# A decoder layer on one core: projection weights loaded together, and a mask probe split into halves

## The diff under test

`wnat` moves into a region that the keys take later and has room for the weights of all eight pairs. The first pair's weights are loaded as before, the second pair's behind the small tensors, and those of the other six in three pieces, each behind one context load. The loads inside the loop of image stores are gone; the ones rows of even batches and the key image of batch 0 now wait until the last weights are transposed, and the key image's two loads stand together, later than before. A mask tile is probed in two halves, one in batch 0 and one in batch 1 of a pair, each ahead of the rounding of the next pair's queries or keys, where before the whole tile was probed at the end of a pair. In the last pair four half probes end the four batches, where before two whole ones ended batches 0 and 2. GpSimd's second store of padding rows moves from the second to the third probe.

```diff
--- before.py
+++ after.py
@@ -211,7 +211,6 @@
         var_eps = sb("var_eps", [128, NT])
         std = sb("std", [128, NT])
         rstd = sb("rstd", [128, NT])
-        wnat = sb("wnat", [128, 3, D])
         wT = sb("wT", [128, 3 * 128])
         woT = sb("woT", [128, D])
         bproj_bc = sb("bproj_bc", [128, D])
@@ -229,7 +228,7 @@
         nrest = sb("nrest", [128, 2, 8])
         nparts = sb("nparts", [128, 2, 24], BF16)
         nmT = sb("nmT", [24, 2, 128], BF16)
-        mask_hi = sb("mask_hi", [128, 8])
+        mask_hi = sb("mask_hi", [128, 2 * NT])
         mask_any = sb("mask_any", [128, 1])
         mask_flag = sb("mask_flag", [1, 1])
         warm = sb("warm", [128, 1])
@@ -301,6 +300,7 @@
         kstack = region_k[:, :].bitcast(BF16).rearrange("p (u h k) -> p u h k", u=2, h=HP)
         kparts = region_k[:, 4 * S2:7 * S2].bitcast(BF16).rearrange("p (u i k) -> p u i k", u=2, i=3)
 
+        wnat = region_k[:, 0:HP * 3 * D].rearrange("p (h c d) -> p h c d", h=HP, c=3)
         raw_2 = region_k[:, 7 * S2:7 * S2 + KFULL * D].rearrange("p (t d) -> p t d", t=KFULL)
         raw_3 = region_b[:, 0:KFULL * D].rearrange("p (t d) -> p t d", t=KFULL)
         assert KFULL * D <= S2
@@ -388,7 +388,7 @@
         small_loaded = sem("small_loaded")
         wproj_loaded = sem("wproj_loaded")
         ctx_loaded = [sem(f"ctx_loaded_{k}") for k in range(B)]
-        wnat_loaded = sem("wnat_loaded")
+        wnat_loaded = [sem("wnat_loaded_0"), sem("wnat_loaded_1"), sem("wnat_loaded_later")]
         mask_loaded = [sem("mask_loaded_0"), sem("mask_loaded_1")]
         keys_loaded = [sem("keys_loaded_even"), sem("keys_loaded_odd")]
         ones_loaded = sem("ones_loaded")
@@ -502,7 +502,7 @@
 
         x_tiles = x.rearrange("b (t p) d -> p (b t) d", p=128)
         out_tiles = out.rearrange("b (t p) d -> p (b t) d", p=128)
-        w_rows = w_qkv.rearrange("(c e) d -> e c d", c=3)
+        w_rows = w_qkv.rearrange("(c h e) d -> e h c d", c=3, h=HP)
         mask_tiles = mask.rearrange("b a (t p) k -> (b a) t p k", p=128)
         CTX_ORDER = (0, 2, 3, 1)
         ctx_home = ((raw_0, raw_0[:, KFULL, :]), (raw_2, tail_2), (raw_3, tail_3), (v_next, v_next[:, KFULL, :]))
@@ -552,7 +552,7 @@
         @block.sync
         def _(sp):
             sp.dma_start(x_in[:, :, :], x_tiles).then_inc(x_loaded, 16)
-            sp.dma_start(wnat[:, :, :], w_rows[0:128, :, :]).then_inc(wnat_loaded, 16)
+            sp.dma_start(wnat[:, 0, :, :], w_rows[:, 0, :, :]).then_inc(wnat_loaded[0], 16)
             sp.dma_start(x1[:, :, :].rearrange("p t d -> p (t d)"), w_proj).then_inc(wproj_loaded, 16)
             ctx_load(sp, CTX_ORDER[0], ctx_home[0], ctx_loaded[0])
             for a in range(2):
@@ -563,12 +563,10 @@
             sp.dma_start(bgate_bc[:, :], bgate.partition_broadcast(128)).then_inc(small_loaded, 16)
             sp.dma_start(wgate[:, :], Wgate).then_inc(small_loaded, 16)
             sp.dma_start(b3_sb[:, :], b3).then_inc(small_loaded, 16)
+            sp.dma_start(wnat[:, 1, :, :], w_rows[:, 1, :, :]).then_inc(wnat_loaded[1], 16)
             for k in range(1, B):
                 ctx_load(sp, CTX_ORDER[k], ctx_home[k], ctx_loaded[k])
-
-            def weights_load(hp):
-                sp.wait_ge(w_T, hp)
-                sp.dma_start(wnat[:, :, :], w_rows[bass.ds(hp * 128, 128), :, :]).then_inc(wnat_loaded, 16)
+                sp.dma_start(wnat[:, 2:HP, k - 1, :], w_rows[:, 2:HP, k - 1, :]).then_inc(wnat_loaded[2], 16)
 
             def image_store(k):
 
@@ -584,14 +582,11 @@
                     sp.dma_start(kstack[64 * a + SHIFT:64 * a + SROWS, u, :, :],
                                  ones.unsqueeze(1).broadcast_to([SROWS - SHIFT, HP, S2])).then_inc(ones_loaded, 16)
 
-            weights_load(1)
-            image_store(0)
+            for k in range(B):
+                image_store(k)
             sp.wait_ge(ones_made, 1)
+            sp.wait_ge(w_T, HP)
             ones_load(0)
-            for k in range(1, B):
-                weights_load(2 * k)
-                weights_load(2 * k + 1)
-                image_store(k)
             for k in range(2):
                 sp.wait_ge(kimg_written[k], 448)
             ones_load(1)
@@ -682,13 +677,15 @@
             pool.affine_select(out=upto[:, :, :], in_=upto[:, :, :], compare_op=ALU.is_ge, fill=0.0, base=0,
                                pattern=[[1, NE], [-1, NE]], channel_multiplier=0).then_inc(consts_made, 1)
             for u in range(1, NT - 1):
-                pool.wait_ge(probe_made, u)
+                pool.wait_ge(probe_made, 2 * u)
                 probe_load(u, 1)
-                if u in (1, 2):
+                if u in (1, 3):
                     pads_store(0, PADS // 2) if u == 1 else pads_store(PADS // 2, PADS)
-                if u in (3, 4):
+                if u == NT - 2:
+                    pool.wait_ge(w_T, HP)
                     pool.wait_ge(kimg_written[0], 224)
-                    keys_load(0, u - 3)
+                    for a in range(2):
+                        keys_load(0, a)
                 if u == NT - 3:
                     pool.wait_ge(ctx_T, 2 * 3)
                     probe_load(NT - 1, 0)
@@ -697,7 +694,7 @@
                 for t in range(2):
                     pool.dma_start(masks[b % 2][:, t, :], mask_tiles[b, t]).then_inc(mask_loaded[t], 16)
 
-            pool.wait_ge(probe_made, NT)
+            pool.wait_ge(probe_made, 2 * NT)
             mask_load(0)
             for k in range(2):
                 pool.wait_ge(kimg_written[k], 448)
@@ -864,11 +861,11 @@
             xn_transposes(1, pair[2], (0, NT))
 
             def weights_T(hp):
-                pe.wait_ge(wnat_loaded, 16 * (hp + 1))
+                pe.wait_ge(wnat_loaded[min(hp, 2)], 48 if hp >= 2 else 16)
                 if hp == 0:
                     pe.wait_ge(wpT_made, 1)
                 for c in range(3):
-                    last = pe.transpose(pair[3][:, c * 128:(c + 1) * 128], wnat[:, c, :], ident[:, :])
+                    last = pe.transpose(pair[3][:, c * 128:(c + 1) * 128], wnat[:, hp, c, :], ident[:, :])
                 last.then_inc(w_T, 1)
 
             def project_qk(hp, c):
@@ -1350,10 +1347,11 @@
                 wait(act, pv_mm, s)
                 act.activation(attnT, pair[1][:, :], ACT.Copy).then_inc(attnT_made, 1)
 
-            def mask_probe(u, slot):
+            def mask_probe(u, slot, half):
                 act.wait_ge(probe_loaded[slot], 16 * (u + 1) if slot else 16)
-                act.activation(mask_sb[:, slot, :], mask_sb[:, slot, :], ACT.Abs,
-                               accum_out=mask_hi[:, u:u + 1]).then_inc(probe_made, 1)
+                keys = slice(0, S2 // 2) if half == 0 else slice(S2 // 2, S2)
+                act.activation(mask_sb[:, slot, keys], mask_sb[:, slot, keys], ACT.Abs,
+                               accum_out=mask_hi[:, 2 * u + half:2 * u + half + 1]).then_inc(probe_made, 1)
 
             std_of(1)
             act.wait_ge(wproj_T, 1)
@@ -1390,15 +1388,13 @@
                     if b + 2 < B or not last:
                         round_dots(*batch_of(hp, b, 2))
                     if b < 2 and not last:
+                        if hp >= 1:
+                            mask_probe(hp - 1, 1, b)
                         round_qkv(hp + 1, b)
                     if half is not None and b >= 2:
                         ctx_cast(half, 0 if b == 2 else 2)
-                    if last and b == 0:
-                        mask_probe(HP - 1, 0)
-                    if last and b == 2:
-                        mask_probe(HP - 2, 1)
-                if not first and not last:
-                    mask_probe(hp - 1, 1)
+                    if last:
+                        mask_probe(*((HP - 1, 0) if b < 2 else (HP - 2, 1)), b % 2)
 
             for hp in range(HP):
                 head_pair(hp)
@@ -1616,7 +1612,7 @@
                     if b + 1 < B or not last:
                         make_dots(*batch_of(hp, b, 1))
                     if last and b == B - 1:
-                        dve.wait_ge(probe_made, NT)
+                        dve.wait_ge(probe_made, 2 * NT)
                         dve.tensor_reduce(mask_any[:, :], mask_hi[:, :], AX.X, ALU.max,
                                           apply_absolute_value=True).then_inc(any_made, 1)
                     make_attn(hp, b)
```

## The program it belongs to

```python
def make_fxp(x):                                   # 12 fraction bits, clipped to +-(8 - 1/4096)
    return jnp.trunc(jnp.clip(x, -c, c) * 4096) / 4096

def _L0_attn_ref(x, w_qkv, w_proj, b_proj):        # B, N, D = 4, 256, 128; 16 heads of 64; w_qkv (3072, 128)
    qkv = jnp.einsum('bnd,ed->bne', x, w_qkv)
    q, k, v = jnp.split(qkv, 3, axis=-1)
    q, k, v = (make_fxp(tohd(q)), make_fxp(tohd(k)), make_fxp(tohd(v)))
    dots = make_fxp(jnp.einsum('bhnd,bhmd->bhnm', q, k) * scale)
    attn = make_fxp(jax.nn.softmax(dots, axis=-1))
    out = make_fxp(jnp.einsum('bhnm,bhmd->bhnd', attn, v))
    out = out.transpose(0, 2, 1, 3).reshape(B, N, h * d)
    return make_fxp(jnp.einsum('bne,de->bnd', out, w_proj) + b_proj)

def _L0_xattn_ref(q, encoder_k, encoder_v, encoder_attention_mask, wo_w, wo_b):
    # 16 heads of 8; keys and values are both ctx_1024 (4, 1601, 128); mask (4, 1, 256, 1601)
    scores = jnp.einsum('bhqd,bhkd->bhqk', qh, kh) + encoder_attention_mask
    weights = jax.nn.softmax(scores, axis=-1)
    ctx = jnp.einsum('bhqk,bhkd->bhqd', weights, vh)
    return jax.nn.relu(ctx.reshape(...) @ wo_w.T + wo_b)

def _L0_ffn_ref(x, Wgate, bgate, W1, b1, W2, b2, Wg, bg, Wl, bl, W3, b3):
    ...                                            # 8 experts, the best 2 for each token

x = x + _L0_attn_ref(_layernorm(x), w_qkv, w_proj, b_proj)
x = x + _L0_xattn_ref(_layernorm(x), ctx_1024, ctx_1024, mask, wo_w, wo_b)
x = x + _L0_ffn_ref(_layernorm(x), ...)
```

## The kernel as it stood

| | before |
|---|---|
| median of 3 runs | 715.03 us (709.02 to 716.03) |
| profiled execution, its own time | 713.96 us |
| its span in the trace | 712.2 us |
| mean granted clock of TensorE | 0.913 of full speed |
| TensorE busy (matmul) | 567.6 us, 80% |
| VectorE busy | 500.5 us, 70% |
| ScalarE busy | 474.0 us, 67% |
| GpSimd busy | 140.7 us, 20% |
| queue with SyncE's DMAs (q1) | 20.31 MB, 9.9% of 16 engines |
| queue with GpSimd's DMAs (q0) | 40.91 MB, 21.2% of 16 engines |

### Profiler output for the unedited kernel

One profiled execution on the slowest core, in us unless ns is written; L12 is line 12 of the kernel. 1 busy time (PEld: TensorE's weight loads), 2 busy tenths in 40 slices (PEclk: granted clock), 3 DMA queues, 4 the chain that ended last, 5 costly groups with the idle time before them and its releaser, 6 DMA issues.

```text
span 712.2 us, 13937 instructions
## 1 busy us (share of the span) xinstructions
PE 567.6 (80%) x5108; PEld 315.4 (44%) x5115; DVE 500.5 (70%) x896; ACT 474.0 (67%) x834; POOL 140.7 (20%) x215
## 2 busy tenths in 40 slices
PE   5798933896886856999988998899896894599992
PEld 3455511553554733333333333333332232599992
DVE  2679831884889897798888887788885522667662
ACT  3888842886889313787867886787674772577760
POOL 5000110000000352431115201230003106223332
PEclk9999985997999976999999999999997777599995
DMA  9530775077053822701091107200005001111113
GB/s 232 169 116 1 205 237 98 1 187 235 16 199 111 229 29 93 237 2 48 1 212 45 48 2 168 89 2 1 2 2 180 2 1 48 37 30 44 41 33 96
DMA packets 31717, 62.89 MB, mean 88 GB/s; under 512 B 4574, under 2 KB 21386, under 8 KB 31204
## 3 DMA queue, kind: packets, MB, share of 16 engines
q0 software_dynamic: 8000, 40.91, 21.2%
q1 hardware_dynamic: 22068, 20.31, 9.9%
q10 hardware_dynamic: 1584, 0.79, 0.4%
HBM read 42.29 MB, written 19.30 MB: 86 GB/s over the span
## 4 chain that ended last, share of the span: by engine, by line
PE 46%; DVE 21%; DMA 12%; ACT 9%; issue 6%; SPq 6%; POOLq 0%; POOL 0%; ACTq 0%; DVEq 0%
DVE smax L1688 12%; PE pair L1102 11%; PE pair L1077 6%; DMA wnat<-in_L_attn_w_qkv 6%; PE pair L1263 6%; SPq L578 4%; PE pair L1032 4%; PE pair L1251 3%; ACT region_p L1442 2%; PE pair L884 2%; ACT region_p L1343 2%; DVE region_p L1591 2%; PE pair L903 2%; PE pair L919 1%; PE pair L932 1%
## 5 line engine op out<-in xcount | busy, mean ns | idle before, releaser
L1688 DVE TENSOR_REDUCE smax<-pair 128x2 f32<-128x1024 f32 x192 | 225.5, 1219 | 54.2 <-PE pair L1032 53.5
L1442 ACT ACTIVATE region_p<-pair 128x1024 f32<-128x1024 f32 (+3 forms) x277 | 217.6, 811 | 68.2 <-PE pair L1077 62.8
L1561 DVE SCALAR_TENSOR_TENSOR region_p<-region_p 128x1024 int16<-128x1024 int16 (+1 forms) x56 | 67.1, 1220 | 9.4 <-ACT region_p L1329 7.9
L1102 PE MATMUL pair<-region_p 128*32 128x256 f32 (+1 forms) x832 | 70.0, 410 | 1.3 <-issue 1.0
L1102 PE MATMUL pair<-region_p,region_b 128*32 128x256 f32 (+1 forms) x832 | 66.5, 391 | 0.4 <-ACT region_p L1449 0.4
L1077 PE MATMUL pair<-region_b,region_k 59*128 59x256 bf16 (+1 forms) x416 | 54.7, 273 | 9.0 <-ACT region_p L1442 3.9
L1032 PE MATMUL pair<-region_k,region_b 56*128 56x512 bf16 (+1 forms) x256 | 44.3, 364 | 16.9 <-DVE smax L1688 15.7
L1343 ACT ACTIVATE region_p<-region_p 128x256 f32<-128x256 int16 x128 | 51.4, 411 | 0.0
L919 PE MATMUL pair<-ident,region_p 128*128 128x128 f32 x256 | 34.7, 279 | 16.2 <-DVE region_p L1594 16.2
L1263 PE MATMUL pair<-region_p 128*128 128x128 f32 x368 | 46.1, 280 | 0.0
L1263 PEld LDWEIGHTS pair<-region_p 128*128 128x128 f32 x368 | 44.2, 197 | 0.0
(11 more groups left out here) (244 smaller groups left out, 975.1 us busy)
## 6 DMA issues: line engine op xcount, KB each, us to landing
kimg<-region_k SPq DMA_DIRECT2D x56, 200.1 KB
region_k<-kimg POOLq DMA_DIRECT2D x8, 1400.9 KB, 15.0
region_b<-in_mask_Bx1xSxS_ff POOLq DMA_DIRECT2D x12, 800.5 KB, 8.5
region_p<-in_mask_Bx1xSxS_ff POOLq DMA_DIRECT2D x4, 800.5 KB, 13.1
region_k<-in_L_ffn_W POOLq DMA_DIRECT2D x3, 1024.0 KB, 9.4
xdisp<-region_x POOLq DMA_DIRECT2D x1, 2322.0 KB, 20.2
region_b<-in_ctx SPq DMA_DIRECT2D x3, 768.0 KB
xdisp<-region_x POOLq DMA_DIRECT2D x1, 2257.5 KB, 23.3
```

Of the source, the lines that this page charges most:

```text
L1102: last = pe.matmul(pair[3][32 * h:32 * h + 32, 512 + s % 2 * S:512 + (s % 2 + 1) * S], v_heads[b % 2][0:rows, t, c:c + 32], pT[0:rows, n / ...
L1442: act.activation(pT[0:rows, first // 3 % 2, k:k + size], home[0:rows, 0:size], ACT.Exp).then_inc(expt_made, 1)
L1561: return dve.scalar_tensor_tensor(out_, floor16, 0.0, floor16, ALU.is_lt, ALU.add)
L1688: last = dve.tensor_reduce(units[:, :, c // 3, c % 3], both, AX.X, ALU.max)
```

## Measured

The edit saved 4.3% of the run time.

| | before | after |
|---|---|---|
| median | 712.12 us of 4 runs (709.02 to 716.03) | 683.45 us of 4 runs (678.65 to 693.09) |
| ratio, with its 95% interval | | 0.9572 [0.9482, 0.9663] |
| profiled execution, its own time | 713.96 us | 678.65 us |
| its span | 712.2 us | 676.9 us |

A forecast was written before the change was run, and what follows sets the result against it. It took the self-attention stage's interlocked TensorE, ScalarE and VectorE pipeline as the bound, stopped twice by weight loads. Sum: 715 - 28.9 (stalls) - 3.5 (clock) + 2 (probes) = 684.6, put at 683 us for smoother seams; range 676 to 693.

The forecast's parts named there:

- Both waits of TensorE for weights go: Self-attention stage: issuing all weights at the start, ahead of every store, removes both TensorE stalls, 28.9 us.
- TensorE's clock comes back: Matmuls right after the two weight stalls in self-attention return to undisturbed speed, saving 3 to 4 us.
- The split probes cost 2 us net: Mask probes in halves add about 0.3 us times eight pairs, some hidden in waits; 2 us added.
- The smoother seam between pairs: Putting the probe inside the head pair smooths the passage between pairs, lowering the forecast from 684.6 to 683 us.
- The later loads of keys and rows of ones cost nothing: No cost summed; as risk, stores, late key load and ones rows become the new wait, about 717 us; slower 0.02.
- the full 32 us: Whole saving counted in self-attention for moving the weights: 28.9 us of stalls plus 3.5 us of clock.
- The buffers of the key images can be used again in time: Image stores and key-part reuse come about 23 us earlier; the cast needing the second store, near 131, fits.

## Looking back

### Why the prediction was right, and which of its steps were not

**The main cause.** The kernel before lost its time because the load of the next pair's 192 KB of weights stood in SyncE's queue behind fourteen stores of a key image, so TensorE waited 28.9 us (22.6 and 6.3) and all engines with it. With nothing changed but the queue that issues these loads, one buffer and whole probes kept, the kernel took 683.08 us against 713.61, and no wait for weights was left; the full change has 683.45 against 712.12. Two things had held the load. SyncE issued the fourteen stores first, from 71.70 to 87.9 us; from ScalarE's queue the same load went out at 74.80 us in place of 87.96. And behind the stores it took 30.28 us to land; from a queue of their own the seven loads took 2.6 to 10.7 us, the longest of them while 3.1 MB of stores, padding rows and masks moved beside it. The stores drained that slowly in the kernel before because 4.6 MB of padding rows moved beside them: with these rows moved away, the load landed after 10.8 us though it stood behind the stores as before. The Trainium skill, page "DMA: Bandwidth & Descriptors", section "Queues, rings and completion order", says that each DMA engine goes round between the queues that have work; the short landings agree. Its section "Issuing engines are not separate DMA queues" says that starting DMAs from several engines saves only the sequencer's time. By that rule alone, as an estimate, the load would have gone out 13.2 us sooner and landed as late after its issue as before, so 9.4 us of the long wait of 22.6 would have been left; none was left, and the measurement decides.

**Both waits of TensorE for weights go (28.9 us): right.** TensorE waits for no weights after. From the second pair's weight transposes to the last pair's, the kernel after needs 139.56 us against 171.10, which is 31.5 us less: 28.9 us of waits and 4.2 us from the two pairs behind a stall, less 1.5 us lost in other pairs, most of it in the first of them.

**TensorE's clock comes back (3 to 4 us forecast): right.** TensorE's granted clock was 0.60 over the long stall, 0.50 from 100 us on, and full speed in the pairs before it. Right behind the stall eight matmuls of the dots (L903) and four of the projection (L884) took 2.02 and 3.26 us against 1.07 and 1.91 at full clock, and the pairs behind a stall took 24.45 and 24.89 us against 22.58 after, 4.2 us together. The page "TensorE: Matmul & The Clock Gate" of the Trainium skill, Part 1, names the levels: 1.2 GHz when idle, 2.4 GHz when busy; the near doubling agrees.

**The split probes cost 2 us net: wrong, in sign and by more than the term's size.** As instructions they do cost: two halves take 2 x (0.872 + 0.200) = 2.14 us, a whole tile 1.53 + 0.19 = 1.72, and the half at the end of the last pair holds VectorE for 3.16 us; the forecast had put 1 us on that wait and then left it out of its sum. The smoother seam between pairs, for which it took off 1.6 us, was worth 1.2 us: from the second pair's weight transposes to the last pair's, the changed kernel with whole probes took 140.78 us and the full change 139.56. But a probe is also the signal that GpSimd waits for before it issues transfers, and that was left out of the sum. With the probes alone changed the kernel took 700.52 us against 713.61: the padding rows that GpSimd stores started 10 to 12 us sooner and overlapped less with the image stores, and the long wait for weights fell from 22.6 to 13.3 us. That the padding rows decide the length of that wait was shown by itself: with them moved to where no image store runs, and the load still behind the stores, the long wait was gone, the load landed after 10.8 us, and the kernel took 687.83 us against 708.9 for the kernel before on the same chip. In the full change this effect has no wait for weights left to act on; what the probes bring there is told below.

**The later loads of keys and rows of ones cost nothing: wrong.** The sum gave the weights the full 32 us, and the late ones rows and key loads only a place among the risks. With the weights moved and the probes as before, the kernel took 691.25 us against 713.61, so 22.4 us. It reached the last pair's weights 30.4 us sooner, but from VectorE's test for a masked key to the first maxima of the cross-attention it took 31.7 us instead of 25.4, with VectorE waiting for ones rows and mask tiles: now that the weights lie where the keys go, the ones rows and 2.8 MB of key loads come at the end, beside the last image stores and the masks.

**Why the sum still came out.** By luck: the two errors are of about one size and opposite. Up to the first maxima of the cross-attention, where the changed stretch ends, the weights alone bring 24.0 us (258.33 to 234.35) and not 32, and the split probes bring 5.3 us beside them (234.35 to 229.06) and do not cost 2. By the medians it is 22.4 us and some 8 us, but these hold the spread of the rest of the kernel too, and the two ratios, 0.9697 and 0.9572, have intervals that overlap. The forecast also set out from 715 us, where the kernel before came to 712.12. A change of one part shows how easily it could have been otherwise: with the last pair's probes a batch earlier in the changed kernel, a wait of 3.16 us went and the kernel took 693.59 us, because the mask tiles were then issued 1.3 us ahead of the ones rows instead of behind them, and 75 KB of these landed 27.64 us after their issue. With GpSimd made to wait for the ones first it took 678.84 us, on a chip where the kernel before took 708.9. That the 5.3 us come from the key loads being issued at 176.80 instead of 189.34 us is read from two traces and was not run by itself.

**The buffers of the key images can be used again in time: right.** The forecast let the casts that must wait for an image store come 23 us sooner without a new wait; ScalarE has none for a store after.

### What to carry to other kernels

A small load that the next step needs should not stand behind bulk stores in one queue: another queue was here worth as much as buffers for all weights, and took none of the space that pushed other loads to the end. When an instruction is also a signal for an engine that issues DMAs, price its move by what is issued sooner or later and what that meets, beside its own duration. Where a tiny transfer and a bulk one become ready together, fix their order by a wait: with the bulk issued 1.3 us ahead of the tiny one in place of just behind it, the first maxima came 13.2 us later (242.29 against 229.06), and with the wait put in 17.0 us sooner again.

### What the runs showed that was not expected

- A load's time to land hung on its queue and on the traffic together: 192 KB took 30.28 us behind stores in the same queue with padding rows beside them, 10.8 us behind the same stores without the padding rows, and at most 10.7 us from another queue with both beside it, in a stretch with the engines 0.85 busy.
- The queue of small things can also lose: 75 KB of ones rows from SyncE's queue took 27.64 us beside 4.4 MB of masks and keys issued from GpSimd within 2 us, and at most 7.8 us with these held back. In the full change the same 4.4 MB went out 0.9 to 2.4 us behind the ones, and these landed in at most 8.8 us; with whole probes, where the last ones went out with 2.8 MB of key loads, they took about 27 us again (190.2 to 217.2). So a separate queue did not shield this transfer from bulk issued just ahead of it or with it; why, no run here shows.
- The untouched rest of the kernel, from the first maxima to the end, took between 447.6 and 455.2 us in eight profiles; between before and after the difference of 6.0 us goes with a stretch at half clock of 27.3 and 20.5 us. Marks at the end of the changed stretch told the causes apart where the spans would have blurred them.
